# Attention pass of a graph network: skip product feature-major and turned back, gate folded into the factors, residual on GpSimd

## The edit

The skip was made per tile, edge-major, as a product with its bias row added by a second matmul. Now TensorE makes it for the whole group as one feature-major product into the bank of the own rows, ScalarE adds the bias and copies it out, and four transposes bring it back. VectorE computes the gate and its complement, multiplies the complement into the factors of the softmax sum, and applies the product to the turned aggregate; ScalarE multiplies the skip by the gate; VectorE adds the two. The PReLU is written as the value plus (1 - a) times its negative part: GpSimd adds the input rows to the value, and VectorE the negative part in one instruction. The blocks of the steps are also reordered: on ScalarE the negative part moves from the head of the step to behind v, and tanh ahead of the two exponentials.

```diff
 
@@ -1809,7 +1811,19 @@
                     g = live(i, 7)
                     if g is not None:
                         s = (u - 7) % 2
-                        affine(pool, S, c, g, normed[s], gam[s], aff[s])
+                        pool.wait_ge(S["normed"], g + 1)
+                        pool.tensor_tensor(tiles(gam[s][:, :]), tiles(normed[s][:, :]),
+                                           c.gamma_row[:, :].unsqueeze(1).to_broadcast([P, TILES, D]), ALU.mult)\
+                            .then_inc(S["scaled_gamma"], 1)
+                        pool.wait_ge(S["scaled_gamma"], g + 1)
+                        wait_from(pool, S["negative"], g - 1)
+                        pool.tensor_tensor(tiles(aff[s][:, :]), tiles(gam[s][:, :]),
+                                           c.beta_row[:, :].unsqueeze(1).to_broadcast([P, TILES, D]), ALU.add)\
+                            .then_inc(S["affine"], 1)
+                        pool.wait_ge(S["affine"], g + 1)
+                        wait_from(pool, S["residual"], g - 1)
+                        pool.tensor_tensor(plus[s][:, :], aff[s][:, :], x1_rows[(u - 7) % 4][:, :], ALU.add)\
+                            .then_inc(S["plus"], 1)
 
                 run_steps(pool, step, 8, 16, 10)
 
@@ -1823,6 +1837,7 @@
                         pe.wait_ge(S["own_in"][s], landed(g, s, 4, 16))
                         wait_from(pe, S["src_done"], g)
                         wait_from(pe, S["own_done"], g)
+                        wait_from(pe, S["skipT"], g - 2)
                         transpose_tiles(pe, b_own, own_rows[s], c)
                         transpose_tiles(pe, b_src, src_rows[s], c).then_inc(S["turned"], 1)
                     g = live(i, 3)
@@ -1837,14 +1852,6 @@
                             pe.matmul(heads[:, j, 4:8], num[s][:, cols], c.gate_heads[:, :], start=True, stop=True)
                             last = pe.matmul(heads[:, j, 8:9], own[:, cols], c.gate_own[:, :], start=True, stop=True)
                         last.then_inc(S["heads"], 1)
-                        wait_from(pe, S["rst"], g)
-                        transpose_tiles(pe, b_num, num[s], c).then_inc(S["num_turned"], 1)
-                        wait_from(pe, S["diff"], g)
-                        for j in range(TILES):
-                            cols = slice(j * P, (j + 1) * P)
-                            pe.matmul(b_skip[:, cols], own[:, cols], c.wskip[:, :], start=True, stop=False)
-                            last = pe.matmul(b_skip[:, cols], c.ones[0:1, :], c.bskip_row[0:1, :], start=False, stop=True)
-                        last.then_inc(S["skipped"], 1)
                     g = live(i, 1)
                     if g is not None:
                         s = (u - 1) % 2
@@ -1855,7 +1862,12 @@
                         pe.matmul(b_scores[:, :], c.head_sum[:, :], prod[s][:, :], start=True, stop=True).then_inc(S["scores"], 1)
                     g = live(i, 3)
                     if g is not None:
-
+                        s = (u - 3) % 2
+                        wait_from(pe, S["rest"], g)
+                        transpose_tiles(pe, b_num, num[s], c).then_inc(S["num_turned"], 1)
+                        pe.wait_ge(S["skipT"], g + 1)
+                        wait_from(pe, S["gated"], g)
+                        transpose_tiles(pe, b_skip, skipT[s], c).then_inc(S["skipped"], 1)
                         wait_from(pe, S["own_copied"], g)
                         transpose_tiles(pe, b_x1, ownT[(u - 3) % 4], c).then_inc(S["own_back"], 1)
                     g = live(i, 0)
@@ -1868,22 +1880,30 @@
                         wait_from(pe, S["prod"], g)
                         wait_from(pe, S["own_copied"], g - 2)
                         pe.matmul(b_k[:, :], c.wk[:, :], ownT[u][:, :], start=True, stop=True).then_inc(S["k_ready"], 1)
+                    g = live(i, 2)
+                    if g is not None:
+                        wait_from(pe, S["skipT"], g)
+                        pe.matmul(b_own[:, :], c.wskip[:, :], ownT[(u - 2) % 4][:, :], start=True, stop=True)\
+                          .then_inc(S["skip_product"], 1)
 
                 run_steps(pe, step, 4, 12, 3)
 
             @block.scalar
             def _(act):
                 def step(i, u):
-                    g = live(i, 7)
-                    if g is not None:
-                        s = (u - 7) % 2
-                        negative_part(act, S, g, aff[s], neg[s])
                     g = live(i, 1)
                     if g is not None:
                         s = (u - 1) % 2
                         act.wait_ge(S["q_ready"], g + 1)
                         wait_from(act, S["prod"], g - 1)
                         act.activation(q[s][:, :], b_qv[:, :], ACT.Identity, bias=c.bq[:, :]).then_inc(S["q_done"], 1)
+                    g = live(i, 4)
+                    if g is not None:
+                        s = u % 2
+                        act.wait_ge(S["z"], g + 1)
+                        wait_from(act, S["keep"], g - 1)
+                        act.activation(th[s][:, :], z[s][:, :], ACT.Tanh, bias=c.gate_bias[:, :], scale=0.5)\
+                           .then_inc(S["tanh"], 1)
                     g = live(i, 2)
                     if g is not None:
                         s = u % 2
@@ -1895,16 +1915,23 @@
                     g = live(i, 4)
                     if g is not None:
                         s = u % 2
-                        act.wait_ge(S["z"], g + 1)
-                        wait_from(act, S["gate"], g - 1)
-                        act.activation(th[s][:, :], z[s][:, :], ACT.Tanh, bias=c.gate_bias[:, :], scale=0.5)\
-                           .then_inc(S["tanh"], 1)
+                        act.wait_ge(S["gate"], g + 1)
+                        act.wait_ge(S["skipped"], g + 1)
+                        wait_from(act, S["mixed"], g - 1)
+                        for j in range(TILES):
+                            cols = slice(j * P, (j + 1) * P)
+                            last = act.activation(gated[s][:, cols], b_skip[:, cols], ACT.Identity, scale=gate[s][:, j:j + 1])
+                        last.then_inc(S["gated"], 1)
                     g = live(i, 1)
                     if g is not None:
                         s = (u - 1) % 2
                         act.wait_ge(S["v_ready"], g + 1)
                         wait_from(act, S["weighted"], g - 1)
                         act.activation(v[s][:, :], b_qv[:, :], ACT.Identity, bias=c.bv[:, :]).then_inc(S["v_done"], 1)
+                    g = live(i, 7)
+                    if g is not None:
+                        s = (u - 7) % 2
+                        negative_part(act, S, g, aff[s], neg[s])
                     g = live(i, 0)
                     if g is not None:
                         s = u % 2
@@ -1915,7 +1942,7 @@
                     if g is not None:
                         s = (u - 3) % 4
                         act.wait_ge(S["own_back"], g + 1)
-                        wait_from(act, S["residual"], g - 3)
+                        wait_from(act, S["plus"], g - 3)
                         act.copy(x1_rows[s][:, :], b_x1[:, :]).then_inc(S["own_copied"], 1)
                     g = live(i, 5)
 ...
                     if g is not None:
@@ -1938,6 +1965,11 @@
                             last = act.activation(x2s_rows[s][:, of], x2_rows[s][:, of], ACT.Identity,
                                                   scale=e.dinv2[:, bass.ds(at(g) * TILES + j, 1)])
                         last.then_inc(S["x2s_rows"], 1)
+                    g = live(i, 2)
+                    if g is not None:
+                        act.wait_ge(S["skip_product"], g + 1)
+                        wait_from(act, S["skipped"], g - 1)
+                        act.activation(skipT[u % 2][:, :], b_own[:, :], ACT.Identity, bias=c.bskip[:, :]).then_inc(S["skipT"], 1)
 
                 run_steps(act, step, 4, 12, 8)
...
 
@@ -1954,11 +1986,32 @@
                         wait_from(dve, S["scores"], g - 1)
                         dve.scalar_tensor_tensor(prod[s][:, :], b_k[:, :], c.bk[:, :], q[s][:, :], ALU.add, ALU.mult)\
                            .then_inc(S["prod"], 1)
+                    g = live(i, 4)
+                    if g is not None:
+                        s = u % 2
+                        dve.wait_ge(S["tanh"], g + 1)
+                        wait_from(dve, S["gated"], g - 1)
+                        dve.tensor_scalar(gate[s][:, :], th[s][:, :], 0.5, 0.5, ALU.mult, ALU.add).then_inc(S["gate"], 1)
+                        dve.tensor_scalar(keep[s][:, :], th[s][:, :], -0.5, 0.5, ALU.mult, ALU.add).then_inc(S["keep"], 1)
+                        dve.wait_ge(S["keep"], g + 1)
+                        dve.tensor_tensor(share[s][:, :, :], rden[s][:, :, :], over_features(keep[s][:, :], HEADS), ALU.mult)\
+                           .then_inc(S["share"], 1)
+                        dve.wait_ge(S["share"], g + 1)
```

(51 more changed lines are left out.)

## What the kernel has to compute

```python
q = (feat @ Wq + bq).reshape(n, H, D)
k = (feat @ Wk + bk).reshape(n, H, D)
v = (feat @ Wv + bv).reshape(n, H, D)
a = jnp.einsum('ehd,ehd->eh', q[src], k[dst]) / jnp.sqrt(jnp.float32(D))
m = jax.ops.segment_max(a, dst, num_segments=n)
ex = jnp.exp(a - m[dst])
den = jax.ops.segment_sum(ex, dst, num_segments=n)
sa = ex / den[dst]
agg = jax.ops.segment_sum(sa[:, :, None] * v[src], dst, num_segments=n)
rst = agg.reshape(n, HD)
skip = feat @ Wskip + bskip
g = jax.nn.sigmoid(jnp.concatenate([skip, rst, skip - rst], axis=-1) @ Wgate + bgate)
rst = g * skip + (1.0 - g) * rst
mu = jnp.mean(rst, axis=-1, keepdims=True)
var = jnp.mean(jnp.square(rst - mu), axis=-1, keepdims=True)
rst = (rst - mu) * jax.lax.rsqrt(var + LN_EPS) * gamma + beta
return jnp.where(rst > 0, rst, prelu_a * rst)
...
x = _layernorm(x + _L1_gnn_ref(x, src, dst, ...))
```

## Where the time went without the edit

| | before |
|---|---|
| median of 3 runs | 9394.54 us |
| profiled execution, own time | 9391.69 us |
| its span | 9389.7 us |
| busy in the span: PE, DVE, ACT, POOL | 7707.5, 6266.7, 4198.3, 5860.0 us |
| stretch 4900 to 5300 us, inside the attention pass: busy PE, DVE, ACT, POOL | 375.17, 381.48, 194.03, 214.84 us |
| granted clock of TensorE in that stretch | 0.70 |
| in that stretch ScalarE waits before v for its product | 153.3 us in 23 times |

### One profiled run, no edit

How to read it: one execution, slowest core, us unless ns; L and a number is a source line. 1 busy time by engine, 2 the same in 40 slices (tenths; PEclk the granted TensorE clock), 3 DMA queues, 4 the chain that set the end, 5 groups by cost and what they waited for, 6 DMA issues and landing times. The chain is left out here.

```text
span 9389.7 us, 143164 instructions
## 1 busy us (share of the span) xinstructions
PE 7707.5 (82%) x26311; PEld 4179.4 (45%) x26311; DVE 6266.7 (67%) x18740; ACT 4198.3 (45%) x8828; POOL 5860.0 (62%) x6603
## 2 busy tenths in 40 slices
PE   4555567999989999999899999979987779975554
PEld 3445553444444444444566666644432225542222
DVE  5777772222244445666799999978988878875555
ACT  3666664444434444555444454445543335530000
POOL 4877777777744444444455555548866546657777
PEclk7666668999999999999867776769985559985555
DMA  3333334555545554555222222227777768863332
GB/s 84 96 93 99 102 97 120 146 146 146 146 141 153 151 151 139 152 153 154 82 74 77 74 76 75 73 76 225 231 203 187 185 176 269 270 208 103 105 103 85
DMA packets 1505118, 1273.63 MB, mean 136 GB/s; under 512 B 318039, under 2 KB 1216596, under 8 KB 1504988
## 3 DMA queue, kind: packets, MB, share of 16 engines
q1 hardware_dynamic: 1349164, 1034.55, 36.4%
q0 software_dynamic: 150528, 236.27, 11.0%
q10 hardware_dynamic: 5296, 1.42, 0.1%
HBM read 751.78 MB, written 529.56 MB: 136 GB/s over the span
## 5 line engine op out<-in xcount | busy, mean ns | idle before, releaser
L1075 POOL DMA_INDIRECT conv_src_rows<-t_h,conv_at_src x784 | 806.7, 1029 | 305.9 <-issue 190.0
L1580 ACT ACTIVATE gcn_y<-bank 64x512 f32<-64x512 f32 (+1 forms) x392 | 232.7, 594 | 1369.5 <-PE bank L1517 1369.5
L713 PE MATMUL bank<-wskip,node_x1T 128*128 128x128 f32 x784 | 303.8, 491 | 523.3 <-ACT node_x1T L743 523.3
L1212 ACT ACTIVATE conv_phi<-bank,phi_b 128x512 f32<-128x512 f32 x588 | 404.0, 687 | 656.1 <-PE bank L1150 656.1
L1268 DVE SCALAR_TENSOR_TENSOR conv_hT<-bank,proj_b,conv_convT 128x512 f32<-128x512 f32 x98 | 73.6, 751 | 846.2 <-ACT conv_convT L1226 846.2
L1502 PE MATMUL bank<-ident,gcn_summed 128*128 128x128 f32 (+1 forms) x1568 | 338.0, 356 | 360.9 <-DVE gcn_summed L1622 353.8
L1149 PE MATMUL bank<-conv_srcT,w_src 128*128 128x512 f32 x1176 | 607.7, 599 | 5.2 <-ACT conv_srcT L1187 3.9
L1150 PE MATMUL bank<-conv_ownT,w_own 128*128 128x512 f32 x1176 | 604.4, 596 | 0.0
L1517 PE MATMUL bank<-gcn_degree,l_row 1*64 1x512 f32 (+1 forms) x784 | 589.6, 841 | 0.0
L1516 PE MATMUL bank<-gcn_agg,gcn_w 128*128 128x512 f32 (+2 forms) x784 | 581.0, 833 | 0.0
L653 POOL DMA_INDIRECT t_place<-node_stage,node_stage_row x392 | 468.2, 1194 | 155.6 <-issue 107.1
(11 more groups left out here) (327 smaller groups left out, 20863.5 us busy)
## 6 DMA issues: line engine op xcount, KB each, us to landing
conv_inv<-inv_count SPq DMA_DIRECT2D x294, 256.0 KB
t_h<-node_h_rows SPq DMA_DIRECT2D x196, 256.0 KB
t_h<-conv_rows SPq DMA_DIRECT2D x196, 256.0 KB, 3.3
gcn_mask<-same_next SPq DMA_DIRECT2D x392, 128.0 KB
gcn_res_rows<-t_x SPq DMA_DIRECT2D x196, 256.0 KB, 2.9
node_x_rows<-x SPq DMA_DIRECT2D x98, 256.0 KB, 3.4
t_x<-node_x_rows SPq DMA_DIRECT2D x98, 256.0 KB
t_x2s<-node_x_rows SPq DMA_DIRECT2D x98, 256.0 KB
```

Of the source, the lines that this page charges most:

```text
L1075: pool.indirect_dma_start(rows_[:, j * D:(j + 1) * D], None, table[:, :], bass.IndirectOffsetOnAxis(ap=index[:, j:j + 1], axis=0))\
```

## On the chip

New time over old: 1.0466, so slower.

The changed kernel takes 9832.42 us, median of 4 runs (9827.14 to 9838.87), against 9395.41 us before on the same chip: ratio 1.0466, 95% interval 1.0449 to 1.0483. It is 437 us slower; the forecast was 9780 us, between 9580 and 9950.

A forecast was written before the change was run, and what follows sets the result against it. The prediction took a closed chain of waits through ScalarE, TensorE and VectorE as the bound: 21.2 us a group against 17.27, 3.9 more, times 98 groups 385 us, so 9780 us, with 9580 to 9950 holding it 8 times in 10.

The forecast's parts named there:

- a ring: Attention pass: waits through ScalarE, TensorE and VectorE come back to themselves, 21.2 us a group against 17.27; chance of slower 0.91.
- the term of the small matmuls: TensorE, after the skip product's copy: twenty small matmuls at 0.27 us each, 5.4 us of the 21.2 us sum.
- the slow end: TensorE idles more, so its clock falls; heads took 0.36 us each early and 0.57 late.
- A side sum of the forecast: If TensorE's clock stayed fast, small matmuls and v product at about half: near 19 us a group.
- The bank's hand-over: The skip product reuses the own rows' bank, so TensorE starts a step only after ScalarE's copy, priced 0.61 us.
- the gain by work: VectorE loses some 2.4 us a group, gets back two tiny instructions and one full-width sum: 1.0 to 1.4 us saved.
- the case that no ring closes: Negative part in time, VectorE's work stays the bound: about 16.1 us a group, 9280 us; chance of faster 0.06.

## Afterwards

### Why the prediction was right

What was forecast: by work alone the change is a gain, but the new order of waits closes a ring, that is a chain of waits that comes back to itself, whose durations added up are the period, the time from one group to the next: 21.2 us where the pass had run at 17.27. So the kernel gets slower by 385 us, to 9780. It got slower by 437 us, to 9832.

- **The main cause is the place of one instruction.** ScalarE makes the negative part of the PReLU (0.62 us) behind v instead of ahead of q. VectorE needs it near the start of its step, ahead of two layernorm statistics and three scans; v needs TensorE's transposes, heads and v product, which need ScalarE's last work of the step before, which needs VectorE's scans. VectorE waits 4.7 us a group for the negative part; the period rose from 17.22 to 21.79 us in the mean of the pass, which makes the pass 439 us longer. With this instruction alone put back to the head of the step the kernel took 9410.6 us, 20 more than the kernel before, so 417 of the 437 us go; moved alone in the kernel before, it made that kernel 578 us slower.
- **The terms of the sum.** One turn of the ring after the change, with the forecast in brackets: end of the carried scan to the end of the scaled rows 5.30 us (5.30); the copy of the skip product 0.58 to its end (0.61); eight transposes and twelve heads (small matmuls that pick the softmax sums and the gate's parts) 5.45 (5.4); the v product until v begins 2.09 (2.08); v and the negative part 1.20 (1.22); a gap of 0.21 that was not in the forecast; from the residual to the end of the next scan 6.66 (6.60). Sum 21.49 against 21.2. Durations of the same instructions before the change priced the ring well, although VectorE's own work, and not this chain, set the pace then. One of these fits is luck: the forecast priced all twenty small matmuls at 0.27 us each. Here the eight transposes took 0.93 us until the first head began, not 2.16, and the twelve heads 4.47, not 3.24; the two misses cancel.
- **What was too small** is the term of the small matmuls. The turn above is one of the short ones: the scans follow each other at 22.70, 21.52, 22.71, 21.48 and 22.34 us, and in the turn before it the transposes and heads took 6.85 us instead of 5.45. TensorE's granted clock tells the two apart. These rows are the stretches from the copy's end to the v product in the long and in the short turn (columns: busy us and instructions of PE, PEld, DVE, ACT, POOL, then granted clock, DMA share, GB/s):

```profile
5079.54:5086.39 6.85, 6.71 (x32) 6.74 (x33) 4.76 (x15) 2.94 (x8) 3.99 (x5) 0.50 0.45 115
5102.24:5107.69 5.45, 5.40 (x33) 5.41 (x33) 4.68 (x15) 2.61 (x8) 2.92 (x3) 0.64 0.53 144
```

In the long turn the clock was at its lower level of 1.2 GHz throughout (0.50), in the short turn for a part only (0.64 in the mean); TensorE had waited for the copy ahead of both, 2.2 and 2.6 us. Over 82 turns from the middle of the pass the term goes from 5.45 to 6.86 us with the granted clock, 6.5 in the mean: 1.1 us above the forecast, and a full turn, 22.4 us, is 1.2 above it. The forecast named this side, that TensorE would idle more and the clock speaks for the slow end; over the stretch from 4900 to 5300 us the clock went from 0.70 to 0.67 and TensorE's busy time from 375 to 289 us. That the total was missed by 52 us only is in part luck: a full turn costs 4.9 us more than before and not 3.9, but the first seven turns, while the pass fills, cost nothing more, and the forecast had charged all 98. A side sum of the forecast does not come out: with the small matmuls and the v product at half it gave a ring near 19 us, where its own terms give 17.5. Nothing else hung on it.
- **The bank's hand-over was rightly seen as a part of the ring, not the whole.** The skip product lies in the bank of the own rows, so TensorE starts a step only when ScalarE has copied it. With the product in another bank and copied earlier, but the negative part still late, the kernel took 9524.4 us: the ring shrinks from 21.79 to 18.57 us and still binds, for VectorE still waits 1.4 us a group for the negative part.
- **The step that failed: the gain by work.** The forecast took 1.0 to 1.4 us a group off VectorE: some 2.4 us of instructions gone, two tiny ones and one full-width sum back, which leaves 0.7 to 1.1 us for that sum. For the case that no ring closes it gave 9280 us. With both waits undone (the negative part back at the head, the skip product in another bank) the kernel took 9384.7 us, no different from before (ratio 0.9985 to 1.0004), and VectorE was busy 382 of 400 us at a period of 17.21 us, as in the kernel before (381 of 400 at 17.22). The difference, the maximum and three mixing instructions had gone, but the new mixing sum took 1.75 us, and the sum of the running maximum and its mask (`att_before`) 1.65 instead of 1.26: both wait for sums on GpSimd, and the change gave GpSimd a third one. Without that third sum, the input rows added to the value, the mixing sum took 0.68 us and the kernel 9286.5 us, so the forecast's gain is there when the sum is gone. The change did not take this addition off VectorE's time; it moved it to where VectorE waits for it. These long sums are no cause of the loss: with both waits undone they were as long as in the changed kernel, and the loss was gone.

What stays open: why the granted clock falls differently in one turn and in the next, and with it the long and the short turns, was not tried.

### What to carry to other kernels

In a software pipeline of in-order engines, follow each moved block around: what it waits for in the same step, who waits for it in the same step, and whether that chain comes back to itself; if it does, its durations added up are the period if no engine's own work is longer, and moving a 0.6 us instruction can cost over 4 us a group. A new use of a buffer is such an edge too: find who must finish before it is written again. Before moving work from VectorE to GpSimd, look whether VectorE's sums of two SBUF operands run at the same time, and price them with the overlap.

### What the runs showed of the hardware

A full-width sum on VectorE whose two operands are both in SBUF does not run beside a full-width sum on GpSimd: the same mixing sum took 0.68 us where GpSimd had none in that time and 1.75 us where it had one, and a sum that began during GpSimd's ended 0.55 us after GpSimd's had ended, whatever its start. GpSimd's sums wait likewise: its third sum took 1.60 us when it began while VectorE's ran, and 1.27 us with the negative part alone put back, where none of these sums of VectorE lay beside it. The subtraction with one operand in PSUM was not touched (0.68 us beside GpSimd's sum).

The Trainium skill states this in "SBUF — State Buffer", section "Who interferes with whom": a VectorE instruction with two SBUF inputs contends with a GpSimd instruction that reads SBUF. The same section of the Trainium skill calls the port pair that the two engines share an exclusive lock. The trace agrees with both for the full-width sums, 0.68 against 1.75 us.
